# Cross-attention values brought to token order by masked copies and products with Wo per row, in place of a trip through memory

### What does this kernel compute?

```python
Q = (q @ wq_w.T + wq_b).reshape(b, H, S, DK)      # H = 16, DK = 8, S = 64
K = (k @ wk_w.T + wk_b).reshape(b, H, S, DK)
V = (v @ wv_w.T + wv_b).reshape(b, H, S, DK)
attn = softmax(einsum('bhqd,bhkd->bhqk', Q, K) * NORM + attn_mask) * attn_mask1
val = einsum('bhqk,bhkd->bhqd', attn, V).reshape(b, S, 128)
x = layernorm(x + val @ wo_w.T + wo_b)            # then the expert layer
```

### What does the change do?

The store to o_scr, the load of vtm, the transposition and the copy valT are gone. ScalarE writes vn four times into vsel, each time scaled per partition by a column that is 1 on the rows of one token of the head and 0 on the others. TensorE then makes, for each of the 8 channels of a chunk and for each half of the item, one product of vsel with the matching rows of Wo, repeated for every token (wo8), and sums the eight in PSUM. The product with Wo moves behind the value products in TensorE's step; the later stages move one step earlier (d, r and q), so the loop has one step less. On ScalarE, the copy to x2 goes behind those of pT, the exponentials of the gate go to the start of the next step, and from step 4 on the copy to qr goes behind the softmax's exponentials. On VectorE, the sums and the addition with the residual (y2) follow the values directly. The tables for it come with two further loads (wo8, and 4 columns of the routing table).

```diff
 # tables and host layout
+ROW_OF = 2 * E + 1 + P
+    row_of = (np.arange(P)[:, None] // CH % TOK == np.arange(TOK)[None, :]).astype(np.float32)
+        "wo8": np.tile(np.asarray(inputs["L0_xattn_wo_w"]).T.reshape(CH, DK, C), (2 * TOK, 1, 1)),
+        vsel = sb("vsel", [P, 2, DK, H, TOK])
...
 # SyncE
+                    sp.dma_start(wo8[:, :, :], a["wo8"]).then_inc(sem("mk_in"), 16)
-                    sp.dma_start(vtm[:, par, :], o_scr[...].rearrange("(t c) -> t c", c=C)).then_inc(slot_sem("vtm_in", par), 16)
-                        sp.dma_start(dst, vn[u * SEQ:(u + 1) * SEQ, :, :]...).then_inc(sem("o_stored"), 16)
...
 # TensorE, phase_bc
-                b, c, d = s - 1, s - 2, s - 4
-                r, q6 = s - 5, s - 6
+                b, c, d = s - 1, s - 2, s - 3
+                r, q5 = s - 4, s - 5
-                    pe.transpose(ps[:, 0, 0:P], vtm[:, par, :], ident[:, :]).then_inc(sem("valT_tr"), 1)
-                    pe.matmul(ps[:, 0, P:2 * P], valT[:, :], xwT[:, 3, :], start=True, stop=True).then_inc(sem("wo_done"), 1)
 # behind the value products, ahead of the logits
+                if live(d):
+                    need(pe, "vsel_done", d)
+                    need(pe, "y2_done", d - 1)
+                    for k in range(DK):
+                        for u in range(2):
+                            half_p = slice(u * SEQ, (u + 1) * SEQ)
+                            mm = pe.matmul(ps[half_p, 0, P:2 * P], vsel[half_p, d % 2, k, :, :].rearrange("p h r -> p (h r)"), wo8[half_p, k, :],
+                                           start=(k == 0), stop=(k == DK - 1))
+                    mm.then_inc(sem("wo_done"), 1)
...
 # ScalarE
+            def select(c):
+                need(act, "vn_done", c, 2, 2)
+                need(act, "wo_done", c - 2)
+                for k in range(TOK):
+                    mm = act.activation(vsel[:, c % 2, :, :, k].rearrange("p d h -> p h d"), vn[:, :, :].rearrange("p g (w d) -> p (g w) d", d=DK),
+                                        ACT.Identity, scale=route[:, ROW_OF + k:ROW_OF + k + 1])
+                mm.then_inc(sem("vsel_done"), 1)
 # order of a step before: qr(s), valT(d), x2(r), pT(c), x2T(r), eB(b), lexp(r)
 # order of a step after:  lexp(q), pT(c), x2(r), eB(b), x2T(r), qr(s), select(c)
...
 # VectorE
-                need(dve, "o_stored", c - 1, 32, 32)
+                need(dve, "vsel_done", c - 1)
 # order of a step before: scores(b), place(q), y2(d), values(c), gate(r), sums(b)
 # order of a step after:  scores(b), place(q), values(c), sums(b), y2(d), gate(r)
```

More of the change, by code:

```diff
@@ L107, in const_tables @@
     part[np.arange(3 * E), E + np.repeat(np.arange(3), E)] = 1.0
-    return {"c_slot": slot, "c_route": np.concatenate([prio, base, run, tri], axis=1), "c_part": part, "c_fill": fill, "c_ids": ids,
+    return {"c_slot": slot, "c_route": np.concatenate([prio, base, run, tri, row_of], axis=1), "c_part": part, "c_fill": fill, "c_ids": ids,
             "c_left": left, "c_right": right.reshape(R0, H * SEQ)}
@@ L116, in build @@
     v_scr = nc.dram_tensor("v_scr", [ITEMS * P * C], FP32, kind="Internal").ap()
-    o_scr = nc.dram_tensor("o_scr", [ITEMS * P * C], FP32, kind="Internal").ap()
     bkt = nc.dram_tensor("bkt", [E * CAP, ROW], FP32, kind="Internal").ap()
@@ L148, in build @@
         br = sb("br", [BIAS_ROWS, 2, H * SEQ], BF16)
-        xwT = sb("xwT", [C, 4, C])
+        xwT = sb("xwT", [C, 3, C])
+        wo8 = sb("wo8", [P, DK, C])
         qb = sb("qb", [C, 1])
@@ L170, in build @@
         exp_g = sb("exp_g", [3 * E, OVER], BF16)
-        route = sb("route", [P, 2 * E + 1 + P])
+        route = sb("route", [P, 2 * E + 1 + P + TOK])
         slot = sb("slot", [SLOTS, SLOT_W])
@@ L215, in build @@
         vn = sb("vn", [P, HP, 2 * DK])
-        vtm = sb("vtm", [P, 2, C])
-        valT = sb("valT", [C, P])
+        vsel = sb("vsel", [P, 2, DK, H, TOK])
         y2 = sb("y2", [P, C])
@@ L408, in phase_b @@
             def phase_b(s, par):
[L409 to L414, removed]
+                b = s - 1
                 if live(b):
@@ L422, in phase_b @@
                         sp.dma_start(dst[:, w], src[w]).then_inc(slot_sem("vbd_in", 1 - par), 16)
[L423 to L428, removed]
             load_qk(0, 0)
@@ L448, in _ @@
             phase_b(5, 1)
-            for s in range(6, ITEMS + 4):
+            for s in range(6, ITEMS + 1):
                 load_qk(s, s % 2)
@@ L504, in phase_b @@
             def phase_b(s, par, between=None):
-                b, d, q = s - 1, s - 4, s - 6
+                b, d, q = s - 1, s - 3, s - 5
                 if live(b):
@@ L542, in _ @@
             pool.tensor_tensor(wg_r[:, :], wg_m[:, :], nhalf[:, 0:1].to_broadcast([P, E]), ALU.pow).then_inc(sem("wgr_done"), 1)
-            for s in range(4, ITEMS + 6):
+            for s in range(4, ITEMS + 5):
                 phase_b(s, s % 2)
@@ L759, in phase_bc @@
                             mm.then_inc(sem("SB_done"), 1)
[L760 to L770, removed]
-                    pe.transpose(ps[:, 0, 0:P], vtm[:, par, :], ident[:, :]).then_inc(sem("valT_tr"), 1)
+                if live(q5):
+                    need(pe, "oh_done", q5)
+                    need(pe, "pos_done", q5 - 1)
+                    counts(q5)
+                    pe.matmul(ps[:, 7, P:P + E], tri[:, :], oh[:, q5, :], start=False, stop=True).then_inc(sem("rank_done"), 1)
                 if live(c):
@@ L791, in phase_bc @@
                     pe.transpose(ps[:, 1, 0:P], x2[:, r, 0:C], ident[:, :]).then_inc(sem("x2T_tr"), 1)
-                if live(d):
-                    need(pe, "valT_ev", d)
-                    pe.matmul(ps[:, 0, P:2 * P], valT[:, :], xwT[:, 3, :], start=True, stop=True).then_inc(sem("wo_done"), 1)
                 if live(c):
@@ L806, in phase_bc @@
                     mm.then_inc(sem("val_done"), 1)
+                if live(d):
+                    if d == 0:
+                        pe.wait_ge(sem("mk_in"), 32)
+                    need(pe, "vsel_done", d)
[6 more added lines that the diff above has]
+                    mm.then_inc(sem("wo_done"), 1)
                 if live(r):
@@ L990, in _ @@
             steps(1, ITEMS + 1, phase_a)
+            def select(c):
+                if c == 0:
+                    act.wait_ge(sem("ffn_in"), 16 * 7)
+                need(act, "vn_done", c, 2, 2)
[4 more added lines that the diff above has]
+                mm.then_inc(sem("vsel_done"), 1)
             def phase_bc(s, par, between=None):
-                b, c, d = s - 1, s - 2, s - 4
-                r = s - 5
-                if live(s):
+                b, c = s - 1, s - 2
+                r, q = s - 4, s - 5
+                if s < 4:
                     need_slot(act, "qk_in", s, par, 32)
@@ L1000, in phase_bc @@
                                    qk[:, par, 1, :, :].rearrange("k c (h r) -> k h r c", r=TOK), ACT.Copy).then_inc(sem("qr_done"), 1)
[L1001 to L1007, removed]
+                if live(q):
+                    need(act, "gate", q, 2, 4)
+                    need(act, "score_done", q - 1)
+                    act.activation(lexp[:, :], lsub[:, :], ACT.Exp, accum_out=lsum[:, :]).then_inc(sem("lsum_done"), 1)
                 if live(c):
@@ L1015, in phase_bc @@
                 if live(r):
-                    need(act, "x2T_tr", r)
-                    need(act, "logit_done", r - 1)
-                    act.activation(x2T[:, :], ps[:, 1, 0:P], ACT.Copy).then_inc(sem("x2T_ev"), 1)
+                    need(act, "y2c_done", r)
+                    need(act, "ln2_rstd", r)
+                    act.activation(x2[:, r, 0:C], y2c[:, :], ACT.Identity, scale=rs[:, 1:2]).then_inc(sem("x2_done"), 1)
                 if live(b):
@@ L1026, in phase_bc @@
                 if live(r):
-                    need(act, "gate", r, 2, 4)
-                    need(act, "score_done", r - 1)
-                    act.activation(lexp[:, :], lsub[:, :], ACT.Exp, accum_out=lsum[:, :]).then_inc(sem("lsum_done"), 1)
+                    need(act, "x2T_tr", r)
+                    need(act, "logit_done", r - 1)
+                    act.activation(x2T[:, :], ps[:, 1, 0:P], ACT.Copy).then_inc(sem("x2T_ev"), 1)
+                if s > 3 and live(s):
+                    need_slot(act, "qk_in", s, par, 32)
+                    need(act, "SB_done", s - 2, 2, 2)
+                    act.activation(qr[:, par, :, :].rearrange("k h (r c) -> k h r c", c=CH),
+                                   qk[:, par, 1, :, :].rearrange("k c (h r) -> k h r c", r=TOK), ACT.Copy).then_inc(sem("qr_done"), 1)
+                if live(c) and s > 2:
+                    select(c)
             phase_bc(0, 0)
@@ L1034, in _ @@
             kq_diffs(ITEMS - 2)
+            select(0)
             phase_bc(3, 1)
@@ L1305, in sums, with y2_sum @@
                 dve.reciprocal(iB[:, b % 2, :], sumB[:, :]).then_inc(sem("iB_done"), 1)
+            def y2_sum(d):
+                need(dve, "x1o_done", d)
```

(20 more changed lines are left out.)

### What does the profiler show before the change?

One profiled execution on the slowest core, in us unless ns is written; L12 is line 12 of the kernel. 1 busy time (PEld: TensorE's weight loads), 2 busy tenths in 40 slices (PEclk: granted clock), 3 DMA queues, 4 the chain that ended last, 5 costly groups with the idle time before them and its releaser, 6 DMA issues.

```text
span 264.8 us, 4842 instructions
## 1 busy us (share of the span) xinstructions
PE 223.0 (84%) x1683; PEld 161.2 (61%) x1683; DVE 167.1 (63%) x455; ACT 113.0 (43%) x255; POOL 102.4 (39%) x108
## 2 busy tenths in 40 slices
PE   7869997999999998989886998959877258999930
PEld 3764665574848393845575897949777133686620
DVE  1655839384848496777768866986966533075650
ACT  2110332445363635443959448574443222365400
POOL 7001030303030303030349169576894332137575
PEclk9988999999999999999986775975956855699995
DMA  5852802321412331299095599996312201630000
GB/s 163 277 223 52 312 12 56 108 50 61 173 62 88 123 132 66 89 218 118 19 132 59 88 87 201 88 83 47 39 24 30 32 11 39 171 85 25 24 21 2
DMA packets 73913, 24.44 MB, mean 92 GB/s; under 512 B 61929, under 2 KB 70568, under 8 KB 73762
## 3 DMA queue, kind: packets, MB, share of 16 engines
q1 hardware_dynamic: 71554, 21.40, 40.1%
q0 software_dynamic: 864, 1.33, 1.7%
q10 hardware_dynamic: 1472, 1.41, 1.6%
HBM read 13.78 MB, written 10.53 MB: 92 GB/s over the span
## 4 chain that ended last, share of the span: by engine, by line
PE 54%; DVE 13%; DMA 10%; issue 9%; POOL 8%; ACT 3%; SPq 2%; POOLq 0%; ACTq 0%; DVEq 0%
PE ps L620 6%; PE ps L805 6%; PE ps L650 5%; PE ps L664 4%; PE ps L609 4%; DMA wo<-in_wo 3%; DMA o_scr<-vn 3%; DVE zs L1231 3%; PE ps L640 3%; DMA vtm<-o_scr 2%; POOL nA L493 2%; PE ps L834 2%; PE ps L893 2%; POOL nB L521 2%; PE ps L868 2%
## 5 line engine op out<-in xcount | busy, mean ns | idle before, releaser
L493 POOL TENSOR_TENSOR nA<-eA,iA 128x1024 f32<-128x1024 f32 x8 | 15.5, 1934 | 83.2 <-DVE iA L1189 83.2
L620 PE MATMUL ps<-mT,xTa 128*64 128x512 f32 x128 | 29.2, 597 | 3.7 <-DVE zs L1231 3.7
L965 ACT ACTIVATE Zs<-ps 128x512 f32<-128x512 f32 x32 | 18.8, 596 | 28.3 <-PE ps L620 28.3
L609 PE MATMUL ps<-xTa,gT 128*128 128x128 f32 x224 | 26.4, 276 | 0.0
L609 PEld LDWEIGHTS ps<-xTa,gT 128*128 128x128 f32 x224 | 25.6, 192 | 1.0 <-issue 1.0
L805 PE MATMUL ps<-vbd,pT 128*128 128x128 f32 x128 | 24.4, 370 | 0.5 <-ACT pT L1012 0.4
L805 PEld LDWEIGHTS ps<-vbd,pT 128*128 128x128 f32 x128 | 23.5, 283 | 0.9 <-issue 0.8
L511 POOL TENSOR_TENSOR pA<-sB,mB 128x512 f32<-128x512 f32 x16 | 16.8, 1050 | 17.0 <-DVE mB L1288 17.0
L1247 DVE TENSOR_REDUCE mA<-ps 128x16 f32<-128x1024 f32 x8 | 9.8, 1224 | 17.1 <-PE ps L650 15.1
L521 POOL TENSOR_TENSOR nB<-eA,mk 128x512 f32<-128x512 f32 x16 | 20.3, 1291 | 0.1
L620 PEld LDWEIGHTS ps<-mT,xTa 128*64 128x64 f32 x128 | 9.3, 136 | 18.0 <-issue 13.5
(11 more groups left out here) (200 smaller groups left out, 453.2 us busy)
## 6 DMA issues: line engine op xcount, KB each, us to landing
bkt<-xt SPq DMA_DIRECT2D x8, 520.0 KB, 3.6
qk_scr<-qk SPq DMA_DIRECT2D x8, 384.0 KB, 2.4
qk<-qk_scr SPq DMA_DIRECT2D x16, 192.0 KB, 5.0
w<-in_w SPq DMA_DIRECT2D x1, 2048.0 KB
xt<-in_c_fill SPq DMA_DIRECT2D x1, 975.0 KB, 5.9
wq<-in_wq SPq DMA_DIRECT2D x2, 258.0 KB, 3.7
wk<-in_wk ACTq DMA_DIRECT2D x2, 256.0 KB, 3.5
xTa<-in_xT SPq DMA_DIRECT2D x2, 256.0 KB, 4.1
```

Source lines behind the costliest of these rows:

```text
L493: pool.tensor_tensor(nA[:, par, :].rearrange("p (h k) -> p h k", k=SEQ), eA[:, :, :], over(iA[:, :], SEQ), ALU.mult).then_inc(sem("nA_done ...
L609: mm = pe.matmul(ps[:, q, (h % 4) * P:(h % 4 + 1) * P], gT[:, h, :], xTa[:, i, :], start=True, stop=True)
L620: mm = pe.matmul(ps[w * SEQ:(w + 1) * SEQ, k, :], xTa[:, j, b * SEQ:(b + 1) * SEQ], mT[:, w, n * 4:(n + 1) * 4, :], start=True, stop=True)
L965: act.activation(Zs[:, b, g:g + 4, :].rearrange("p g e -> p (g e)"), bank((q + 2) % 4), ACT.Copy).then_inc(sem("Z_ev"), 1)
```

### What were the times without the change?

| what | value |
|---|---|
| time, median of 3 runs (lowest, highest) | 266.85 us (266.68, 267.27) |
| profiled execution: its own time, its span | 266.73 us, 264.8 us |
| mean granted clock of TensorE | 0.864 of full speed |
| busy share: TensorE, VectorE, ScalarE, GpSimd | 84%, 63%, 43%, 39% |
| chain of waits, by engine | PE 54%, DVE 13%, DMA 10%, issue 9%, POOL 8%, ACT 3% |

### Did it help?

Change in run time: +4.9%.

The changed kernel took 280.06 us (median; 278.76 to 280.87), the kernel before 267.06 us beside it: 1.049 times the time, 95% interval 1.044 to 1.054. It is slower by about 13 us, outside the range of the prediction. The profiled execution took 278.76 us, its span is 277.0 us (before: 264.8 us).

What follows compares the result with a forecast made beforehand. Bounds: TensorE's nearly gapless queue, partly at the lower clock, alternating with waits for the values' memory trip. Five steps lose about 4.5 us, tail gains 2 to 3, start up to 1: about 1 us slower, 267.8 us, range 261 to 274.

Steps and rivals of the forecast that it cites:

- A new wait for x2 behind the two copies of pT: TensorE's transposition of x2, ahead of the value products, waits for ScalarE's later copy: about 1.1 us of new waiting per step.
- Less of the lower clock: In the cross-attention steps, a busier TensorE spends less time at the lower clock: 0.8 us a step gained.
- the forecast's step (8.8 us): One cross-attention step goes from 7.9 to 8.8 us, so five steps lose about 4.5 us.
- The memory waits: TensorE no longer waits in the steps for the values' trip through memory: 0.4 us a step gained.
- Added products: On TensorE, sixteen half-sized products per item (1.90 us) replace a transposition and a product (0.64 us): about 1.0 us net.
- The tail: Behind the last value product, a chain of about 7 to 8 us against 9.8 us before: 2 to 3 us gained.
- The start: At the start of the stage, the missing copy valT gains up to 1 us.

### Why was the prediction wrong?

The change replaces a trip of the cross-attention's values through memory by four masked copies on ScalarE and sixteen small products with Wo on TensorE per item, and it reorders the queues. The prediction was 267.8 us, in a range of 261 to 274 us, after 266.85 us; the measured time is 280.06 us. Slower was right, but it was held at a chance of only 0.51; the size was wrong.

The main cause of the measured outcome is the place of one short copy. ScalarE's copy to x2 was moved behind its two copies of pT, and the transposition of x2 stands in TensorE's queue ahead of the value products. TensorE therefore stands 1.09 us in every step, and right behind that wait its granted clock is 0.50 of full speed, the lower of its two levels (1.2 of 2.4 GHz), so that the value products take 3.5 us instead of 2.0 us. A step takes 10.25 us where it took 7.9 us. With that copy alone put back ahead of the copies of pT, the changed kernel took 270.36 us, 1.021 times the kernel before instead of 1.049: more than half of the loss. Its steps took 8.9 us. With useless products put in the wait, and x2 as late as in the changed kernel, the profiled execution took 271.56 us and its steady steps 8.65 us at a granted clock of 1.00; two of the four runs of that kernel stayed at 278.32 and 280.24 us.

The Trainium skill ("TensorE: Matmul & The Clock Gate", Part 1: The HAM clock gate) says that the engine has these two clock states and that activity releases the higher one. The trace shows both: 1.00 up to the wait, 0.50 in the value products behind it, and 1.00 throughout the steady steps in which useless products filled the wait.

Step by step:

- *A new wait for x2 behind the two copies of pT, about 1.1 us per step.* Right: 1.09 us. Not all of it is new: the kernel before waited 1.5 us for x2 in the five steps from the end of item 2's value products to the end of item 7's.
- *Less of the lower clock, 0.8 us a step gained.* This is the step that failed. The prediction found a new wait and in the same breath assumed, without a reason, that the lower clock would cost less. The mean granted clock of the five steps did rise, from 0.74 to 0.83, and gave nothing back: what is left of the lower clock now lies on the value products in every step, while before it fell in part on waits and on the scores' products, which it hardly slows (1.95 us against 1.93). In the five steps the mean of the value products went from 2.70 to 3.47 us, while the eight transpositions of the weights went from 1.48 to 1.07 us. Together that is about 0.4 us a step lost instead of 0.8 us gained: about 1.2 of the 1.45 us by which the forecast's step (8.8 us) missed the measured one (10.25 us), and over five steps about 6 of the 12 us between 267.8 and 280.06.
- *The memory waits, 0.4 us a step gained.* About right: TensorE waited 1.7 us for vtm in the five steps before, and now never.
- *Added products, 1.0 us per item net.* That is about their length, and the kernel hardly paid it: with half of them left out it took 279.47 us, and its steps were no shorter. They stand beside 4.2 us of VectorE's work, which TensorE has to wait for anyway. (The net sum took the product that went, 0.64 us, from a stretch at the lower clock and the added ones, 1.90 us, from the higher one, where the old product took 0.39 us.)
- *The order on VectorE* was left out. The sums and y2 now come ahead of the gate, so its result oh is out 4.2 us after the value products, where it was out 1.7 to 2.3 us after them before. TensorE's rank needs oh, and the transpositions of the weights stand behind the rank. With the products with Wo moved ahead of the value products, TensorE waited 1.8 us for oh instead of 1.09 us for x2, a step came to 11.55 us, and the kernel took 280.77 us: the wait moved, and nothing was gained.
- *The tail, 2 to 3 us gained.* Right: 2.9 us from the last value product to the first products behind the last count, and for the reason given: the last item's product with Wo ends 6.9 us behind its value products, where it ended 9.6 us behind them before.
- *The start, up to 1 us gained.* Wrong: item 2's value product ends 1.4 us later. The added work at the start doesn't explain it: with only the x2 copy put back, that work all there, it ended 0.7 us earlier than before the change. In that trace item 1's value products took 2.02 us, and 3.53 us in the changed kernel's.
- *The expert layer* was taken as unchanged. It took 1.8 us more (46.0 us, before 44.2); in each of its first two tiles the second layer's products took 1.22 us, and 0.71 us before. No run tested why; with half of the products with Wo left out the expert layer took 44.2 us, and with the x2 copy put back 45.8 us.

The scores' products before, from the timeline, at a granted clock of 1.00 (first line) and of 0.50 (second):

```profile
170.58 1.93 PE L756 MATMUL ps<-qk,qr 48*64 48x64 bf16 x32
...
181.36 1.95 PE L756 MATMUL ps<-qk,qr 48*64 48x64 bf16 x32
```

VectorE's order before, from the timeline of one step, shows the old place of the gate between values and sums:

```profile
181.24 0.61 DVE L1297 TENSOR_TENSOR vn<-ps,iB 64x128 f32<-64x128 f32 x2 [2.31 <-PE ps L805]
...
182.69 0.23 DVE L1342 TENSOR_SCALAR oh<-ps,lpm 128x8 bf16<-128x8 f32 x1
182.83 1.21 DVE L1303 TENSOR_REDUCE sumB<-eA 128x16 f32<-128x1024 f32 x1
```

ScalarE's copy to qr, which the change moved late in the step, is not a cause: with it put back at the start of the step the kernel took 279.84 us.

What stays open: with x2 back in its place the kernel is still 2.1% (0.8 to 3.3%) above the kernel before. In its trace the five steps take 5.0 us more than before (8.9 us against 7.9 us each) and the expert layer 1.6 us more, against 2.8 us gained in the tail and 0.7 us at the start. The longer way to oh on VectorE and the added products would fit the steps, but no run put the gate back ahead of the sums and y2. And the copy's place alone, moved in the kernel before, cost that kernel 1.8%, where it accounts for 2.8 points in the changed one. There the value products were no slower than before (a mean of 2.90 us against 2.87); that the other reorderings make the changed kernel more sensitive to the same wait is argued, not shown.

The Trainium skill ("PSUM — Partial Sum Buffer", Engine vs sequencer instructions) says that ScalarE's and VectorE's queues are strictly first in, first out, and that products start and end in program order. That is why a copy of 0.4 us behind two of 1.08 us together could hold back value products that didn't need it; every step of the trace after shows them in that order.

### What carries over to other kernels?

When a change puts a new wait in front of TensorE's work, price what follows at the lower clock too: here a 1.09 us wait cost about 1.5 us more in the products behind it in every step, though waits as long cost nothing more in some steps of other runs. Draw the step of a software pipeline as a ring, the work over all engines that leads from one step's products to the next one's, with what stands in series and what stands beside it, before pricing added work: half of sixteen products beside another engine's 4.2 us gave back next to nothing when left out, while the place of one 0.4 us copy in series cost about 2.8% of the time. When a queue's order is changed, keep first what another engine's next step waits for.

### What did the runs show of the hardware that was not expected?

Ten useless products of 1.26 us made a step 1.6 us shorter in the profiled execution, in whose steady steps the granted clock stayed at 1.00; two other runs of that kernel gained nothing. In the changed kernel's trace a wait of 1.09 us was followed by the lower clock in every step. A wait is not enough to bring it: with half of the products with Wo left out, one wait of 1.47 us for x2 was followed by value products of 1.96 us, and with only the x2 copy moved in the kernel before, waits of 1.65 and 1.09 us by 1.95 us. Nor does a short wait prevent it: with x2 early, where TensorE waited at most 0.6 us right ahead of them, four of six value products were still slowed in whole or in part (2.8 to 3.6 us). What decides between these was not measured.
